# Down projection of a two-block kernel: integers widened by GpSimd itself, four integer buffers, scaled results kept in PSUM

## The diff under test

The second half (e = 1) of each group's integers is widened by a GpSimd copy and no longer by a DMA. The int8 buffers, and the bf16 ones, become four each (they were two and three), the int8 ones in memory that an earlier stage has left. The scaled product goes to the upper half of the same PSUM bank, and the addition reads it there, tile by tile; scaling and addition alternate. TensorE, before it writes to a set of banks again, waits for the additions where it waited for the scaling, and the joined products are issued with the odd group's half first.

```diff
@@ -305,10 +305,11 @@
         sil = [wk(GW) for _ in range(3)] + [freed[:, u * GW:(u + 1) * GW] for u in range(SIL - 3)]
         up_copy = wk(3 * GW).rearrange("p (u t) -> p u t", u=3)
         used[0] = 0
-        hq8 = [wk(NI * GW // 4).bitcast(I8).rearrange("p (m t) -> p m t", m=NI) for _ in range(2)]
-        HB = 3
+        HB = 4
+        spare_at = (SIL - 3) * GW
+        hq8 = [freed[:, spare_at + u * NI * GW // 4:spare_at + (u + 1) * NI * GW // 4].bitcast(I8)
+               .rearrange("p (m t) -> p m t", m=NI) for u in range(HB)]
         hqb = [wk(NI * GW // 2).bitcast(BF16).rearrange("p (m t) -> p m t", m=NI) for _ in range(HB)]
-        yd = [wk(GT * D).rearrange("p (t n) -> p t n", t=GT) for _ in range(2)]
         ones = sb("ones", [P, P])
         spread = sb("spread", [P, P])
 
@@ -341,8 +342,7 @@
         n4 = sems("xmax_steps", "xmax_spread", "x_scale_steps", "x_integers", "x_first_steps", "x_first_transposed", "x_first_placed", "x_widened_0", "x_widened_1",
                   "xqT_ready_0", "xqT_ready_1", "gate_done", "up_done", "silu_ready", "up_copied",
                   "h_pool_ready", "h_vector_ready", "hmax_ready", "hmax_steps", "hmax_spread", "h_scale_steps", "h_vector_steps",
-                  "h_integers", "h_widened_00", "h_widened_01", "h_widened_10", "h_widened_11",
-                  "h_widened_20", "h_widened_21", "down_done", "down_scaled",
+                  "h_integers", "h_widened_0", "h_widened_1", "h_widened_2", "h_widened_3", "down_done", "down_scaled",
                   "out_ready", "out_stored")
 
         def wait(eng, s, v):
@@ -495,7 +495,9 @@
 
         def h_widened(g, e):
 
-            return n4[f"h_widened_{g % HB}{e}"], 16 * (g // HB + (0 if g % HB == 0 and e == 0 else 1))
+            if e:
+                return n4["h_pool_ready"], len(pool_blocks) + g + 1
+            return n4[f"h_widened_{g % HB}"], 16 * (g // HB + (0 if g % HB == 0 else 1))
 
         def h_integers(g, e):
 
@@ -795,8 +797,11 @@
                     half = slice(down_blocks(g, e).start, down_blocks(g, e).stop)
                     pool.wait_ge(*h_integers(g, e))
                     wait(pool, n4["down_done"], GT * (g - HB + 1))
-                    nc.gpsimd.dma_start(hqb[g % HB][:, half, :], hq8[g % 2][:, half, :])\
-                        .then_inc(h_widened(g, e)[0], 16)
+                    if e:
+                        widened = nc.gpsimd.tensor_copy(hqb[g % HB][:, half, :], hq8[g % HB][:, half, :])
+                    else:
+                        widened = nc.gpsimd.dma_start(hqb[g % HB][:, half, :], hq8[g % HB][:, half, :])
+                    widened.then_inc(h_widened(g, e)[0], 1 if e else 16)
 
         @block.scalar
         def _(act):
@@ -1068,12 +1073,12 @@
                 for e in range(2):
                     if g < 2 and e == 0:
                         continue
-                    if (g, e) == (2, 0):
+                    if (g, e) == (HB, 0):
                         act.wait_ge(n4["h_vector_steps"], FIRST_WIDENED[-1])
-                    elif g >= 2:
-                        act.wait_ge(*h_widened(g - 2, e))
+                    elif g >= HB:
+                        act.wait_ge(*h_widened(g - HB, e))
                     half = slice(down_blocks(g, e).start, down_blocks(g, e).stop)
-                    nc.scalar.activation(hq8[g % 2][:, half, :], hT[:, half, g * GW:(g + 1) * GW], ACT.Copy, scale=fq)\
+                    nc.scalar.activation(hq8[g % HB][:, half, :], hT[:, half, g * GW:(g + 1) * GW], ACT.Copy, scale=fq)\
                         .then_inc(n4["h_integers"], 1)
 
         @block.vector
@@ -1565,24 +1570,23 @@
             dve.wait_ge(n["h_scale_steps"], 3)
 
             def scale_down(g, t):
-                if t % 2 == 0:
-                    wait(dve, n["out_ready"], 2 * (g - 2) + t // 2 + 1)
+                bank = banks[GT * (g % 2) + t]
+                wait(dve, n["out_ready"], 2 * (g - 2) + t // 2 + 1)
                 dve.wait_ge(n["down_done"], GT * g + t + 1)
-                v.tensor_tensor(yd[g % 2][:, t, :], banks[GT * (g % 2) + t][:, 0:D], sdrow[:, :], ALU.mult)\
-                    .then_inc(n["down_scaled"], 1)
-
-            def add_down(g, e):
-                dve.wait_ge(n["down_scaled"], GT * g + 2 * e + 2)
-                apart(dve)
-                two_tiles = x_sb[:, g * GT + 2 * e:g * GT + 2 * e + 2, :]
-                v.tensor_tensor(two_tiles, yd[g % 2][:, 2 * e:2 * e + 2, :], two_tiles, ALU.add)\
-                    .then_inc(n["out_ready"], 1)
+                v.tensor_tensor(bank[:, D:2 * D], bank[:, 0:D], sdrow[:, :], ALU.mult).then_inc(n["down_scaled"], 1)
+
+            def add_down(g, t):
+                dve.wait_ge(n["down_scaled"], GT * g + t + 1)
+                ins = v.tensor_tensor(tile(g * GT + t), banks[GT * (g % 2) + t][:, D:2 * D], tile(g * GT + t), ALU.add)
+                if t % 2:
+                    ins.then_inc(n["out_ready"], 1)
 
             for g in range(NG):
-                for t in range(GT):
+                scale_down(g, 0)
+                for t in range(1, GT):
                     scale_down(g, t)
-                add_down(g, 0)
-                add_down(g, 1)
+                    add_down(g, t - 1)
+                add_down(g, GT - 1)
 
         @block.tensor
         def _(pe):
@@ -1875,7 +1879,7 @@
             pe.wait_ge(n0["w_transposed_2"], 16 * W_PARTS)
 
             def down(g):
-                wait(pe, n["down_scaled"], GT * (g - 1))
+                wait(pe, n["out_ready"], 2 * (g - 1))
                 for e in range(2):
                     if (g, e) == (0, 0):
                         for m in range(NI // 2):
@@ -1892,9 +1896,9 @@
                         if e and not joined:
                             last.then_inc(n["down_done"], 1)
                     if joined:
-                        wait(pe, n["down_scaled"], GT * g)
+                        wait(pe, n["out_ready"], 2 * g)
                         for t in range(GT):
-                            for half in range(2):
+                            for half in (1, 0):
                                 rows = slice(half * IR, (half + 1) * IR)
                                 last = mm(banks[GT * half + t][:, 0:D], hqb[g % HB][rows, full, t * P:(t + 1) * P],
                                           wdT[rows, full, :], half == 1, half == 0)
```

## The program it belongs to

```python
x = x + xattn_one_head(layernorm(x), ctx)
x = x + ffn(layernorm(x))
x = x + xattn_16_heads(layernorm(x), ctx)
def l1_ffn(x, clip_x, clip_down, w_gate, w_up, w_down):   # x: 4 x 1024 x 256, 704 hidden units
    xq = act_fake_quant(x, clip_x[0])
    gate = einsum('bsh,ih->bsi', xq, weight_fake_quant(w_gate))
    up = einsum('bsh,ih->bsi', xq, weight_fake_quant(w_up))
    h = act_fake_quant(silu(gate) * up, clip_down[0])      # one scale from max(abs(h)) over everything
    return einsum('bsi,hi->bsh', h, weight_fake_quant(w_down))
x = x + l1_ffn(layernorm(x), ...)
```

## Where the time went without the edit

| what | value |
|---|---|
| time, median of 3 runs | 537.85 us (536.61 to 539.06) |
| profiled execution: time, span of the core | 538.12 us, 536.0 us |
| mean granted TensorE clock | 0.977 of full speed |
| TensorE / VectorE / ScalarE / GpSimd busy, share of the span | 91% / 85% / 71% / 64% |
| scale for h known; last addition to x begins (from the span's start) | 502.7 us; 532.15 us |

### Its profile

How to read it: one execution, slowest core, us unless ns; L and a number is a source line. 1 busy time by engine, 2 the same in 40 slices (tenths; PEclk the granted TensorE clock), 3 DMA queues, 4 the chain that set the end, 5 groups by cost and what they waited for, 6 DMA issues and landing times. The chain is left out here.

```text
span 536.0 us, 11065 instructions
## 1 busy us (share of the span) xinstructions
PE 487.9 (91%) x3154; PEld 335.7 (63%) x3154; DVE 454.4 (85%) x1343; ACT 380.9 (71%) x1060; POOL 342.6 (64%) x457
## 2 busy tenths in 40 slices
PE   7889999999999987999999999999999965889486
PEld 6667877787787753666566666666666652333264
DVE  2559888999999977899999888898988855999777
ACT  3565555566655647889999988888888824999581
POOL 1034554555655554988798898899988832888331
PEclk9999999999999999899999999999999987999789
DMA  7930202022132175666568887766566551432198
GB/s 273 403 135 1 40 1 41 3 39 40 20 62 40 22 198 102 119 118 119 97 125 135 159 157 132 124 116 115 114 111 102 109 98 38 101 80 59 63 350 303
DMA packets 144987, 59.84 MB, mean 112 GB/s; under 512 B 136384, under 2 KB 138144, under 8 KB 144032
## 3 DMA queue, kind: packets, MB, share of 16 engines
q1 hardware_dynamic: 140896, 50.59, 43.5%
q0 software_dynamic: 3600, 8.39, 4.7%
q10 hardware_dynamic: 432, 0.18, 0.1%
HBM read 13.13 MB, written 4.19 MB: 32 GB/s over the span
## 5 line engine op out<-in xcount | busy, mean ns | idle before, releaser
L1590 PE MATMUL bank<-arena,work 128*128 128x256 f16 (+2 forms) x1536 | 216.9, 300 | 13.1 <-DMA work<-work 12.1
L1590 PEld LDWEIGHTS bank<-arena,work 128*128 128x128 f16 x1536 | 147.6, 99 | 80.2 <-issue 13.9
L1590 PE MATMUL bank<-work 128*128 128x128 f32 (+3 forms) x704 | 124.3, 324 | 4.6 <-ACT work L882 2.0
L1590 PEld LDWEIGHTS bank<-work 128*128 128x128 f32 (+1 forms) x704 | 99.0, 191 | 13.8 <-POOL work L679 3.4
L715 POOL TENSOR_TENSOR work<-work,small 128x770 f32<-128x770 f32 (+1 forms) x63 | 76.0, 1227 | 19.3 <-ACT small L990 18.8
L724 POOL TENSOR_TENSOR work<-work 128x770 f16<-128x770 f32 (+1 forms) x62 | 82.9, 1358 | 5.0 <-ACT work L985 4.7
L965 ACT ACTIVATE work<-bank,small 128x77 f32<-128x77 f32 x160 | 64.3, 414 | 1.1
L1342 DVE TENSOR_REDUCE small<-bank 128x5 f32<-128x385 f32 (+1 forms) x96 | 55.2, 575 | 9.2 <-PE bank L1590 9.2
L1188 DVE BATCH_NORM_STATS2 small<-x_sb 128x6 f32<-128x256 f32 x128 | 51.2, 417 | 4.7 <-DMA x_sb<-in_x 3.7
L985 ACT ACTIVATE work<-work 128x770 f16<-128x770 f32 (+1 forms) x64 | 46.1, 720 | 2.2 <-DVE work L1382 1.4
L707 POOL TENSOR_TENSOR x_sb<-x_sb,sdrow 128x256 f32<-128x256 f32 x32 | 23.3, 728 | 32.9 <-DVE sdrow L1250 32.9
(11 more groups left out here) (176 smaller groups left out, 870.8 us busy)
## 6 DMA issues: line engine op xcount, KB each, us to landing
work<-work POOLq DMA_DIRECT2D x11, 384.0 KB, 3.2
out_x<-x_sb SPq DMA_DIRECT2D x7, 512.0 KB, 3.8
x_sb<-in_x SPq DMA_DIRECT2D x3, 1024.0 KB, 19.7
work<-work POOLq DMA_DIRECT2D x11, 256.0 KB, 2.7
work<-work SPq DMA_TRANSPOSE x105, 3.5
xn<-xn POOLq DMA_DIRECT2D x3, 384.0 KB, 2.8
arena<-in_Wk SPq DMA_DIRECT2D x1, 1024.0 KB, 8.8
arena<-in_Wq_T SPq DMA_DIRECT2D x1, 1024.0 KB, 11.8
```

The source lines that it names most:

```text
L1590: return nc.tensor.matmul(o_, l, r, start=start, stop=stop)
```

## Forecast, written ahead of the run

The prediction took widening DMAs up to 516 us, then full TensorE and VectorE, as the bound. VectorE's 7 x 2.64 + 3 x 0.6 = 20.3 instead of 22.1 us gained 1.8 us, giving 536.0 us, range 533.6 to 539.0.

## On the chip

About level: a run takes 0.47% less time than it did.

| what | before | changed kernel |
|---|---|---|
| time, median of 20 runs | 537.87 us | 535.38 us |
| ratio to before, 95% interval | | 0.9953 (0.9936 to 0.9969) |
| span of the profiled execution | 536.0 us | 534.5 us |
| stage: ScalarE's first integers of h to the end of the last addition | 502.71 to 533.44: 30.73 us | 503.09 to 532.05: 28.96 us |
| end of the last addition to the end of the span | 2.56 us | 2.45 us |

The kernel became 0.5% faster, 2.5 us at the median. The stage in the profiled executions is 1.77 us shorter. It starts 0.38 us later in this execution, so the spans differ by only 1.5 us; "stage" is therefore the measure in what follows, and always means these two marks.

The account below looks back on a forecast made before the run.

Parts of the forecast that it names:

- What is removed: Last 33 us: half the widening traffic goes, and with it the wait on the 5.09 us landing and VectorE's idle times.
- the 5.09 us landing: A widening DMA's landing in the chain of waits before the change; the prediction said its wait would go.
- What set the pace before: Last 33 us: widening DMAs sharing queues with stores until 516 us, then TensorE and VectorE full, about 2.5 us a group.
- The figure of 17.7 us for seven groups without waits: VectorE's seven groups at 2.5 us each, set against the 22.1 us they needed before.
- What VectorE costs afterwards: Seven groups from group 1: eight instructions of 0.33 us, 2.64 us a group, plus three 0.6 us gaps: 20.3 us.
- the way to the slower side: VectorE writing to and reading PSUM at 0.40 us pitch: 24.2 us for seven groups, kernel 540.0 us; slower had chance 0.14.
- The copies: GpSimd's widening: at most 1.9 ns a column, 4.9 us per two groups against VectorE's 5.9; expected faster, off the path.
- The sum: VectorE's seven groups from group 1's scaling to the last addition: 20.3 instead of 22.1 us, a gain of 1.8 us.

## Review

### Why the time was right and its reason wrong

The main cause of the gain is the number of int8 buffers. ("Stage" is the time from ScalarE's first integers of h to the end of the last addition to x, in one profiled execution of each kernel.) With four of them instead of two, and nothing else changed in the kernel before, the stage fell from 30.73 to 28.81 us, as far as with the whole change (28.96 us), and the kernel took 0.9968 of its time before (0.9943 to 0.9993); the whole change took 0.9953 (0.9936 to 0.9969). The two intervals overlap, so the times alone can't tell whether the rest of the change helps; by the stage the rest costs 0.15 us. Compared on one chip, the changed kernel with three bf16 buffers had a median of 534.90 us (6 runs) and the int8 buffers alone 536.36 us (10 runs), so the rest may gain something that the stage does not show; where is open.

What made the loss: with two int8 buffers ScalarE could begin a group's integers only when the widening DMA of two groups back had landed. That closes a loop of a landing, ScalarE's integers (1.57 us for a first half) and the next issue. ScalarE's waits in it were 3.1 us in all; with four buffers they are zero. Not all of them cost time. Two of them (0.42 and 0.82 us) held back the widening of group 3's first half, which was issued 8.78 us into the stage, 0.15 us before the first store of finished rows, and took 5.09 us to land; TensorE stood still for it for 1.99 us. After the two later ones (1.43 and 0.39 us) TensorE had no further wait. With the int8 buffers alone that widening was issued 7.30 us into the stage, 1.64 us before the first store, landed in 3.2 us, and TensorE began group 3 2.0 us earlier; that is about what the stage became shorter by, 1.92 us.

Behind the long wait TensorE's granted clock fell to 0.50 (1.2 GHz), from about 518.0 to 521.4 us, and the products of groups 3 and 4 took 6.12 us where those of groups 1 and 2 had taken 4.47 us. With four int8 buffers the clock stayed at 1.00 there, in every kernel that had them. What the lower clock cost by itself is not shown: group 4's first half landed only at 519.6 us, where TensorE at full clock would have come at about 518.9 us (an estimate: 516.71 and half of 4.47 us) and waited. With the int8 buffers alone groups 3 and 4 took 6.19 us at full clock, with 1.38 us of waits for group 4's landings in it.

Point by point:

- **What is removed (the step that failed).** The prediction said that the halved widening traffic would take away the wait on the 5.09 us landing and VectorE's idle times, and gave the extra buffers no part in it. When DMAs widened the second halves again in the changed kernel, hence with all the traffic, the stage was 29.47 us, still 1.26 us below before, although a landing took 5.1 us at the median against 3.2 us before. With the copies and the results in PSUM but the old number of buffers, hence with half the traffic, the same landing took 5.15 us, TensorE waited the same 1.99 us for it, and the stage was 31.85 us, 1.1 us above before (in time 1.0029, 0.9999 to 1.0060). Taking the traffic off was worth 0.5 us of stage with four buffers and the results in PSUM (29.47 against 28.96), and cost 0.4 us with the results in SBUF (28.81 against 29.22). That ScalarE waited for landings stood in the trace before; the prediction read the chain's DMA and asked how long it was, not what had let it be issued so late. Nor do the stores share the widening's queue, as it said: they have SyncE's own, and what both share is the 16 DMA engines (48% of their time for the widening and 33% for SyncE's queue, from 502.5 to 535 us).
- **What set the pace before (half right).** The prediction took TensorE and VectorE as both full after 516 us. VectorE waited for TensorE there, 1.68 and 1.60 us, and TensorE was full in part because it ran at half its clock. The figure of 17.7 us for seven groups without waits should read 17.5 (7 x 2.5); the sum does not use it.
- **What VectorE costs afterwards (right).** Forecast were 2.64 us a group and three gaps of 0.6 us at the joined products, 20.3 us for seven groups from group 1 on. Measured were 2.66 us, gaps of 0.51 to 0.54 us and 20.26 us. Nothing was counted ahead of group 1, and from the stage's start to its first scaling it is 8.67 us before and 8.70 us after. VectorE writing to PSUM and reading from it keeps its pitch of 0.33 us, so the way to the slower side, a pitch of 0.40 us, did not come.
- **The copies (right).** Bounded at 1.9 ns a column, expected faster and off the path: 1.0 ns a column, and nobody's last wait.
- **What the copies and the results in PSUM are worth together.** With four buffers, copies alone lengthen the stage from 28.81 to 29.22 us and results in PSUM alone to 29.47 us; both together give 28.96 us. By these single executions they need each other and gain nothing in the stage beside the buffers. The copies shorten TensorE's waits for landings (1.3 us in all against 2.5 with the buffers alone), but VectorE pays: with results in SBUF two additions take up to 3.17 us instead of 1.28 under a copy; with results in PSUM each group has two more instructions and TensorE's joined products leave VectorE idle three times. The Trainium skill's page "SBUF — State Buffer" (Who interferes with whom) says that a VectorE instruction with two SBUF inputs contends with a GpSimd instruction that reads SBUF, and one with at most one SBUF input does not, outside VectorE's 2-port modes; this case's trace agrees, 3.17 against 1.28 us with two, and an unchanged 0.41 us for an addition that reads PSUM and SBUF.
- **The sum (right in size, by the price of VectorE).** A gain of 1.8 us was forecast; the stage gave 1.77 us, the median 2.5 us (1.7 to 3.4 us by the interval of the ratio). The sum came out because it took VectorE as the pace once the waits were gone, whatever took them away. That they went was luck: the buffers that took them away were in the same change, and without them the same reasoning would have met a stage of 31.85 us.

Not tried: TensorE waiting only for the scaling while the additions still read the same PSUM banks, so the gap of 0.54 us was not measured away on its own. The Trainium skill's page "PSUM — Partial Sum Buffer" (PSUM bank collisions raise a hardware error) asks to guard a bank even where the addresses differ; no run here shows it.

### What to carry to other kernels

When a DMA landing stands on the chain of waits, look first at what let it be issued: an engine that waits for an old landing before it makes new input closes a loop, and more buffers on the producer's side open it, even where the other landings become slower by it (3.2 to 4.8 us at the median here). See too what stands behind a long wait of TensorE: here half its clock, and 6.12 us for 40 products instead of 4.47. A change of three parts with the right total can be two parts that cancel beside one that carries it; undo each part and do the carrying one alone before believing any. A price by pitch, instruction by instruction on the engine that will set the pace, was good to 0.1 us in 20.

### What was not expected of the hardware

- A GpSimd copy from int8 to bf16 took 1.05 us for 1,024 columns and 1.47 us for 1,536. The first one took 1.96 us, while VectorE was casting and scaling SBUF data beside it; whether that was the reason was not tried.
- VectorE's additions with both inputs in SBUF took up to 3.17 us for two beside a GpSimd copy, instead of 1.28 us; the copies stayed at 1.48 us. VectorE paid alone.
- VectorE scaling from one half of a PSUM bank into the other kept the 0.33 us pitch of scaling into SBUF.
- A widening DMA of 384 KB issued 0.15 us before the first store, or 0.39 us behind it, took 5.09 and 5.15 us to land, with all of the widening traffic and with half of it. Issued 1.07 and 1.64 us before the first store, the same one took 2.5 and 3.2 us. Whether the store is the reason was not tried.
- TensorE's granted clock was 0.50 from about 518.0 to 521.4 us in the kernel before, and from about 518.4 to 521.8 us in the changed kernel with the old number of buffers. In both TensorE had just begun again behind a wait of 1.99 us. In the six kernels with four int8 buffers it was 1.00 from 509 us to the last products.
